# The experts' second bias added to landed results on GpSimd, and the order of four queues changed

## The diff under test

GpSimd adds `b2` (a float32 copy `b2s`, loaded once) to the landed `rp` of batch i+2 in turn i: tiles 0 and 1 ahead of the low parts of the attention output, tiles 2 and 3 behind them. In turns 1 to 6 TensorE leaves the two products with the bias out. In the merge of batches 0 and 1 they stay. Four queues are exchanged: GpSimd's addition of `bo` goes behind those additions and waits for the whole normalisation; ScalarE takes exponential 15 ahead of the eviction of values 2; VectorE takes two of the second maxima ahead of the last query; TensorE merges tiles 2 and 3 ahead of values 0.

```diff
--- before.py
+++ after.py
@@ -57,7 +57,7 @@
 SECOND_ROOMS = [("e_chosen", (0, 16 * KB), "a1_woh a1_wol"), ("e_xc1", (0, 16 * KB), "a1_xn a1_ath"),
                 ("e_inner", (0, 16 * KB), "a1_pr"),
                 ("e_inner", (16 * KB, 7600), "a1_mx a1_ident a1_kl a1_mpick a1_rs a1_rx"),
-                ("e_gt0", (0, 3 * X_SPAN), "a1_x"), ("e_gt0", (8 * KB, 8 * KB), "a1_bc"),
+                ("e_gt0", (0, 3 * X_SPAN), "a1_x"), ("e_gt0", (8 * KB, 8 * KB), "a1_bc a1_b2s"),
                 ("e_gt0", (16 * KB, 8 * KB + 32), "a1_vals a1_pick a1_mt a1_sums"),
                 ("e_gt0", (32 * KB + 32, 16 * KB), "a1_pvs a1_atl"), ("e_gt0", (56 * KB + 64, 8 * KB), "a1_ql"),
                 ("e_gt0", (64 * KB + 64, 64 * KB - 96),
@@ -561,7 +561,7 @@
         atl=([P, C, T], F32R), pvs=([P, C, T], F32), mt=([P, T], F32R), rs=([P, TQ], F32), rx=([P, TQ], F32R),
         xn=([P, NT, D], F32), x=([P, XS, NT, D] if route else [P, XS, X_SPAN // 4], F32), xr=([P, C, T], F32), mr=([P, 2 * T], F32), wch=([P, C, ES], F32R),
         wcl=([P, C, ES], F32R), bcol=([P, 1], F32), tie=([P, G], F32), lg=([P, T], F32), gmax=([P, GB], F32),
-        perm=([P, T], F32), chosen=([P, NT, ES], F32), bq=([P, C], F32), bo=([P, D], F32), b2h=([ES, D], F32R),
+        perm=([P, T], F32), chosen=([P, NT, ES], F32), bq=([P, C], F32), bo=([P, D], F32), b2h=([ES, D], F32R), b2s=([ES, D], F32),
         b2l=([ES, D], F32R), rp=([ES, NT, GT, D], F32), permb=([ES, T], F32R), sums=([S2, H, DK], F32),
         nstats=([P, NT, 6], F32), nmv=([P, NT, 2], F32), nmark=([P, 1], F32), nve=([P, NT], F32), nn=([P, 2, NT], F32))
     small = "ident mhalf gate part stats mv mark ve rstd"
@@ -577,7 +577,7 @@
         allot(late, "qh ql xth xtl woh wol pr ath atl pvs rs rx lg gmax perm chosen xn x")
         allot(turned_place, "mr")
     else:
-        allot(early, "wqh wql xth xtl rp xn permb b2h b2l bo x qh ql pvs woh wol pr ath atl kbd kl mpick vals pick bc mx "
+        allot(early, "wqh wql xth xtl rp xn permb b2h b2l bo x qh ql pvs woh wol pr ath atl kbd kl mpick vals pick bc b2s mx "
                      "mt rs rx sums bq " + small)
     wqh, wql, woh, wol, kl, mpick, kbd, v, pick, bc, mx, ident, mhalf, gate, part, stats, mv, mark, ve, rstd, qh, ql, \
         xth, xtl, pr, ath, atl, pvs, mt, rs, rx, xn, xs = (tile[n] for n in (
@@ -594,7 +594,7 @@
         raw_c = early.over(n_("raw_c"), [P, C, ES], n_("wcl"))
         sums = pick
     else:
-        bq, bo, b2h, b2l, rp, permb, sums = (tile[n] for n in "bq bo b2h b2l rp permb sums".split())
+        bq, bo, b2h, b2l, b2s, rp, permb, sums = (tile[n] for n in "bq bo b2h b2l b2s rp permb sums".split())
         b2 = early.over(n_("b2"), [ES, D], n_("b2l"))
     blank = xr[:, 0, :] if route else late.over(n_("blank"), [P, C * P], n_("bc"))[:, :]
     picks = blank[:, 0:C * S2].rearrange("p (c s) -> p c s", c=C)
@@ -625,6 +625,7 @@
         bo_in = sem(n_("bo_in"))
         bo_gated, bo_added, sums_done = sem(n_("bo_gated")), sem(n_("bo_added")), sem(n_("sums_done"))
         rp_in, permb_in = [sem(n_(f"rp_in{t}")) for t in range(NT)], sem(n_("permb_in"))
+        b2_in, rp_biased = sem(n_("b2_in")), sem(n_("rp_biased"))
 
     last_turn = lambda i: isinstance(i, int) and i == B - 1
     first_turn = lambda i: isinstance(i, int) and i == 0
@@ -872,6 +873,8 @@
             for q in range(4):
                 front.written(sp, q)
             load_output_weight(sp)
+            front.groups_read(sp, 3)
+            sp.dma_start(b2s[:, :], io["b2"]).then_inc(b2_in, 16)
 
         def store_normed(i):
             sp.dma_start(tokens(io["xn_out"][i - 1]), xn[:, :, :]).then_inc(xn_st, 16)
@@ -982,10 +985,19 @@
 
         def add_bias(j):
 
+            pool.wait_ge(normed, NT * (j + 1))
             for t in range(NT):
-                pool.wait_ge(normed, NT * j + t + 1)
                 pool.tensor_tensor(xs[:, place_of(j), t], xs[:, place_of(j), t], bo[:, :], ALU.add)\
                     .then_inc(bo_added, 1)
+
+        def add_experts_bias(j, ts):
+
+            if isinstance(j, int) and j == 2 and 0 in ts:
+                pool.wait_ge(b2_in, 16)
+            for t in ts:
+                pool.wait_ge(rp_in[t], 16 * GT * (j + 1))
+                for a in range(GT):
+                    pool.tensor_tensor(rp[:, t, a], rp[:, t, a], b2s[:, :], ALU.add).then_inc(rp_biased, 1)
 
         def weigh_sums(i):
 
@@ -1010,7 +1022,9 @@
                 pool.tensor_tensor(nn[:, 1, :], nve[:, :], mhalf[:, :], ALU.pow).then_inc(nrstd_done, 1)
             if merge and not last:
                 power(i + 1)
-                add_bias(i + 1)
+                pool.wait_ge(normed, NT * (i + 2))
+                if ahead_by(i, 2):
+                    add_experts_bias(i + 2, (0, 1))
             if merge and last:
                 for k, uses in WV:
                     pool.wait_ge(full[k], uses.n(B - 2, "q", 1) + 1)
@@ -1024,6 +1038,10 @@
                 pool.tensor_tensor(quarter(atl, q), quarter(pvs, q), f(quarter(ath, q)), ALU.subtract).then_inc(a_lo, 1)
             if route and ahead_by(i, 2):
                 first_norm(pool, i + 2, range(C))
+            if merge and ahead_by(i, 2):
+                add_experts_bias(i + 2, (2, 3))
+            if merge and not last:
+                add_bias(i + 1)
             if merge and last:
                 after[0].low_parts(pool, 0)
                 after[0].low_parts(pool, 1)
@@ -1032,7 +1050,7 @@
                 pool.wait_ge(full["m"], M.n(i, "sum", 0) + 1)
                 weigh_sums(i + 1)
 
-        turns(pool, turn, 3 if route else 1)
+        turns(pool, turn, 3 if route else 2)
         if route:
             power(B - 1)
 
@@ -1114,10 +1132,9 @@
             if merge and last:
                 after[0].transposed(act, None, (2, 3))
                 after[0].mixes_high(act, 0, 0, (0, 1))
-            for h in range(12, 15):
+            for h in range(12, 16):
                 exp(h)
             values(2)
-            exp(15)
             if tail:
                 second_norm(i, (2, 3))
             if first_turn(i):
@@ -1406,8 +1423,9 @@
             if not last:
                 queries(j, (1, 2))
                 maxima(i, 0)
+                maxima(i, 1, (0, 1))
                 queries(j, (3,))
-                maxima(i, 1)
+                maxima(i, 1, (2, 3))
                 maxima(i, 2)
             for t in range(NT):
                 k, uses = WV[t % 2]
@@ -1533,13 +1551,17 @@
                 pe.wait_ge(permb_in, 16 * (j + 1))
             pe.wait_ge(free[k], uses.n(i, "merge", t // 2))
             out, cols = bank[k], slice(t * P, (t + 1) * P)
-            pe.matmul(out[:, :], permb[:, cols], b2h[:, :], start=True, stop=False, skip_group_check=True)
-            pe.matmul(out[:, :], permb[:, cols], b2l[:, :], start=False, stop=False, skip_group_check=True)
-            pe.wait_ge(rp_in[t], 16 * GT * (j + 1))
+            biased = i is not None and not first_turn(i)
+            if biased:
+                pe.wait_ge(rp_biased, GT * (NT * (i - 1) + t + 1))
+            else:
+                pe.matmul(out[:, :], permb[:, cols], b2h[:, :], start=True, stop=False, skip_group_check=True)
+                pe.matmul(out[:, :], permb[:, cols], b2l[:, :], start=False, stop=False, skip_group_check=True)
+                pe.wait_ge(rp_in[t], 16 * GT * (j + 1))
             for a in range(GT):
                 col = t * P + a * G
                 last = pe.matmul(out[a * G:(a + 1) * G, :], f(permb[:, col:col + G]), rp[:, t, a, :],
-                                 start=False, stop=True, skip_group_check=True)
+                                 start=biased, stop=True, skip_group_check=True)
             last.then_inc(full[k], 1)
 
         def behind(pe, p):
@@ -1648,14 +1670,14 @@
                 merge_tile(i, i + 1, 0)
                 merge_tile(i, i + 1, 1)
             scores(i, i, 1)
+            if merging:
+                merge_tile(i, i + 1, 2)
+                merge_tile(i, i + 1, 3)
             values(0)
             if merge and last_:
                 pe.wait_ge(free["t"], TB.n(B - 2, "mt", 0) + 1)
                 pe.wait_ge(free["w"], W.n(B - 2, "o", 1) + 1)
                 after[0].transposes(pe, None, (0, 1))
-            if merging:
-                merge_tile(i, i + 1, 2)
-                merge_tile(i, i + 1, 3)
             scores(i, i, 2)
             values(1)
             if merge and last_:
```

## The program it belongs to

```python
inner = relu(einsum('bnesd,esdf->bnesf', permuted, W1) + b1)
result_permuted = einsum('bnesf,esdf->bnesd', inner, W2) + b2
result = einsum('bnesd,bntes->bntd', result_permuted, perm)
...
x = x + tanh(g_ffn[0]) * L0_ffn(layernorm(x))
x = x + tanh(g_xattn[1]) * L1_xattn(layernorm(x), ctx, ctx, mask)   # q + bq, ... , @ Wo.T + bo
x = x + tanh(g_ffn[1]) * L1_ffn(layernorm(x))
```

## The kernel as it stood

| | us |
|---|---|
| median of 3 runs (range) | 1412.66 (1412.23 to 1416.72) |
| the profiled execution: its own time, its span | 1413.93, 1412.0 |
| busy PE, DVE, ACT, POOL over the span | 1288.8, 896.0, 570.6, 439.0 |
| second attention, 914 to 962 us: PE, DVE, ACT, POOL busy of 48 | 45.96, 31.16, 15.92, 12.52 |
| granted TensorE clock there, share of full speed | 1.00 |
| first bias product of turn 5 and of turn 6 | 957.51, 1007.72 |
| in 860 to 1008 us: TensorE's maxima products (L1497) waited for VectorE | 1.9, 3 times |

### Its profile

How to read it: one execution, slowest core, us unless ns; L and a number is a source line. 1 busy time by engine, 2 the same in 40 slices (tenths; PEclk the granted TensorE clock), 3 DMA queues, 4 the chain that set the end, 5 groups by cost and what they waited for, 6 DMA issues and landing times.

```text
span 1412.0 us, 28174 instructions
## 1 busy us (share of the span) xinstructions
PE 1288.8 (91%) x10632; PEld 913.4 (65%) x10632; DVE 896.0 (63%) x1562; ACT 570.6 (40%) x1033; POOL 439.0 (31%) x362
## 2 busy tenths in 40 slices
PE   6998999999999788877899999999994899999997
PEld 5775777677667567413355665675672677777776
DVE  6964776777665556535466665675664577777762
ACT  3345434443444354443543243234234333333331
POOL 3221653355321100000461131133122644444440
PEclk9999999999999999988999999999997899999999
DMA  9757145422423586998973454256104211111100
GB/s 332 217 173 252 69 135 171 155 75 80 140 88 101 178 252 212 397 375 305 405 238 109 129 177 160 77 177 203 36 19 137 77 58 57 59 59 59 59 30 30
DMA packets 126083, 214.08 MB, mean 152 GB/s; under 512 B 27193, under 2 KB 48185, under 8 KB 121915
## 3 DMA queue, kind: packets, MB, share of 16 engines
q1 hardware_dynamic: 126011, 213.09, 44.9%
HBM read 130.18 MB, written 82.88 MB: 151 GB/s over the span
## 4 chain that ended last, share of the span: by engine, by line
PE 57%; issue 18%; DVE 8%; ACT 6%; DMA 5%; POOL 3%; SPq 3%; DVEq 0%; POOLq 0%; ACTq 0%
PE b L154 11%; PE b L156 10%; PE b L155 10%; PE b L1525 3%; PE b L1700 3%; PE b L1701 3%; PE b L1702 3%; PE b L1978 3%; DVE f_mix L2193 2%; PE b L1622 2%; SPq L669 2%; PE b L1630 2%; PE b L2011 2%; PE b L1497 2%; DMA s_rp<-e_xc 2%
## 5 line engine op out<-in xcount | busy, mean ns | idle before, releaser
L1095 ACT ACTIVATE a_pr<-b 120x512 f32<-120x512 f32 x256 | 133.8, 602 | 125.8 <-PE b L1525 125.8
L1286 DVE TENSOR_REDUCE a_mx<-b 128x4 f32<-128x480 f32 x256 | 151.9, 650 | 3.9 <-PE b L1497 3.8
L1024 POOL TENSOR_TENSOR a_atl<-a_pvs,a_ath 128x512 fp32r<-128x512 f32 x64 | 80.7, 1294 | 128.6 <-ACT a_ath L1139 128.6
L981 POOL TENSOR_TENSOR a_rstd<-a_ve,a_mhalf 128x4 f32<-128x4 f32 x16 | 16.2, 1012 | 308.4 <-DVE a_ve L1208 308.4
L1700 PE MATMUL b<-a_woh,a_ath 128*128 128x512 f32 x256 | 105.7, 413 | 5.0 <-POOL a_atl L1024 5.0
L154 PE MATMUL b<-a_xth,a_wqh 128*128 128x512 f32 x256 | 103.9, 406 | 0.0
L1701 PE MATMUL b<-a_wol,a_ath 128*128 128x512 f32 x256 | 102.5, 400 | 0.0
L1702 PE MATMUL b<-a_woh,a_atl 128*128 128x512 f32 x256 | 102.3, 400 | 0.0
L1423 DVE SCALAR_TENSOR_TENSOR a_x<-b,a_gate,a_x 128x512 f32 (+1 forms) x64 | 47.8, 747 | 85.4 <-PE b L1702 85.3
L156 PE MATMUL b<-a_xth,a_wql 128*128 128x512 f32 x256 | 101.2, 395 | 0.0
L155 PE MATMUL b<-a_xtl,a_wqh 128*128 128x512 f32 x256 | 101.1, 395 | 0.0
(11 more groups left out here) (233 smaller groups left out, 3153.6 us busy)
## 6 DMA issues: line engine op xcount, KB each, us to landing
a_rp<-s_rp SPq DMA_DIRECT2D x128, 256.0 KB, 4.5
s_x<-a_x SPq DMA_DIRECT2D x16, 1024.0 KB, 4.2
s_rp<-e_chosen SPq DMA_DIRECT2D x16, 1024.0 KB, 7.7
s_rp<-e_xc SPq DMA_DIRECT2D x16, 1024.0 KB, 8.6
a_xr<-in_x_t SPq DMA_DIRECT2D x8, 1024.0 KB, 6.7
a_x<-in_x SPq DMA_DIRECT2D x8, 1024.0 KB, 8.9
s_xn<-a_xn SPq DMA_DIRECT2D x8, 1024.0 KB, 4.7
e_xc<-s_xn SPq DMA_DIRECT2D x16, 512.0 KB, 6.3
```

The costliest lines, as they stand in the source:

```text
L1024: pool.tensor_tensor(quarter(atl, q), quarter(pvs, q), f(quarter(ath, q)), ALU.subtract).then_inc(a_lo, 1)
L1095: act.activation(pr[:, h % RING, :], bank[k][0:S2, :], ACT.Exp, scale=SCALE)\
L1286: dve.tensor_reduce(mx[:, t, :, r], bank[k][:, 0:HJ * S2].rearrange("p (a s) -> p a s", a=HJ), AX.X, ALU.max).then_inc(free[k], 1)
```

## Forecast, written ahead of the run

The prediction took TensorE, busy 45.96 of 48 us, to set turns 1 to 6 of the second attention. Its sum was 1412.7 - 14.6 - 7.3 - 3.5 = 1387.3, called 1388 us for small residues, range 1380 to 1400.

## Timing with the edit

New time over old: 0.9771, so faster.

The changed kernel takes 1381.96 us (median of 4, 1380.76 to 1382.79) against 1414.16 us (median of 4, 1412.23 to 1416.72) of the kernel before: a ratio of 0.9771, 95% interval 0.9750 to 0.9791, or 32 us less. The forecast was 1388 us, in a range of 1380 to 1400.

The account below looks back on a forecast made before the run.

Parts of the forecast that it names:

- Products left out: TensorE, turns 1 to 6 of the second attention: two full products fewer per tile save 2.4 us a turn, 14.6 us.
- Transposes' wait: Second attention: TensorE's 1.04 us wait for the normalised rows before the transposes vanishes in seven turns, 7.3 us.
- Exchanges on VectorE and ScalarE: Second attention: exchanging maxima and queries fills VectorE's 0.66 us wait, which holds TensorE's next maxima; 0.5 x 7 = 3.5 us.
- GpSimd's additions "cost nothing on the path": 16 GpSimd additions a turn, 21.7 us, bring its work to 34 us in a turn of 46, costing the path nothing.
- The rival in the forecast: GpSimd's chain outlasts the turn, holding value products or merges 5 to 7 us a turn: 1420 us; chance of slower 0.05.

## Afterwards

### Why the prediction was right in its sum and not in its terms

The forecast of 1388 us held, with 1382 measured, but by terms that missed in both directions, so that the sum came this close is partly luck. The main cause of the 32 us is that TensorE, which sets the turn, has less to do and waits less: turns 1 to 6 of the second attention fell from 50.2 to 45.6 us on average, 27.8 us in all, and the second attention began 4.5 us earlier. Term by term, from the timelines: 16.9 us for the products left out, 8.3 for the earlier merges (1.2 a turn, 1.0 in turn 0), 6.2 and 4.5 for the exchanges on VectorE and ScalarE in the second attention and ahead of it, less 5.3 that GpSimd's additions cost. That is 30.6 us of the 31.4 between the two profiled executions.

**Products left out: the mechanism right, the size too small.** The forecast took 0.66 us a tile, 2.4 us a turn, from first bias product to first result product. The timeline shows 2.92 us a turn (6.52 us for four tiles before, 3.60 after). Of these 0.11 belong to the new place of tiles 2 and 3, as they went from 3.31 to 3.20 us with the merges moved and the products kept; 2.81 us a turn and 16.9 in six are the products'. Beyond the two products of 0.23 us, the changes between the 128x128 and the 128x32 shape around them go as well: at such a change one product starts 0.33 us behind the one before it, and now eight result products of one tile follow eight of another without a break. The Trainium skill, "TensorEngine Tiling (Array Packing)", section "Key Properties", states that changing the tiling mode drains TensorE; the trace agrees in that a change costs time, 0.33 us against 0.23.

**Transposes' wait: right in size, with a useless half in its reason.** The forecast let TensorE's wait of 1.04 us for the normalised rows go because merges come earlier and because `bo` no longer runs beside the normalisation. The distance from the value products to the transposes fell from 2.08 to 0.97 us. But with the addition of bo put back ahead in the changed kernel, the normalisation took 3.86 us again, the transposes did not wait and the time was 1381.06 us. So only the merges' place counts there, though with `bo` ahead the rows are ready just 0.2 us before the transposes and not 2.1. With the earlier merges and the later `bo` alone the turn was 1.26 us shorter.

**Exchanges on VectorE and ScalarE: the largest miss.** The forecast gave them 0.5 us in seven turns of the second attention, 3.5 us. Two things were wrong: a turn of the second attention gained 0.9 us, and the lines stand in the function that both attentions run, while the first attention was left out of the sum. With the two exchanges alone the kernel took 0.9902 of the time before, 14.6 us less (interval 10 to 17). TensorE's product of the third maxima waited for VectorE in both attentions, 0.6 us at a time in the second and 0.4 in the first. The first attention's turns fell from 46.15 to 45.15. The first attention then ended some 9 us earlier: its last store of normed rows started at 486.5 to 488.1 us in three kernels without the exchanges and at 476.2 to 480.8 in four with both. At ScalarE's first write of `a_mt` in the second attention the mean lead is 7 us (689.1 against 695.9), with 4 to 6 us of scatter between kernels on either side; how much the experts between hand back can't be told from single profiles.

**GpSimd's additions "cost nothing on the path": wrong, by about 5 us.** The forecast weighed only whether GpSimd's chain fits the turn, and it does: 16 additions took 20.1 us and not 21.7, the chain ends 2 us ahead of the next turn's first merge product, and GpSimd then waits 9.9 us. What was missed is that GpSimd holds up VectorE. Two short VectorE operations on `a_rx`, 0.23 and 0.35 us alone, take up to 1.3 us each beside the additions, and TensorE's product that spreads their result waits for them, in three of turns 1 to 6 and up to 0.6 us. With the additions left out, every turn took 45.31 us, against 45.30 to 45.95. In turn 0 the wait was 1.98 us, where it was 1.13 in the kernel before and 0.26 with the additions left out. Behind it the granted clock of five microseconds averaged 0.72 and eight products started every 0.43 us, at the 1.2 GHz level; with the additions left out it was 1.00. Turn 0 took 54.97 us without the additions and 58.66 with them (57.98 in the kernel before), which ate the gain forecast for it.

The rival in the forecast, that GpSimd's chain outlasts the turn and costs 5 to 7 us a turn, did not come: the value and merge products waited for no sum and no addition.

**The parts do not simply add.** Alone, the bias on GpSimd gave 1.7 us a turn, the earlier merges with the later `bo` 1.26, the exchanges 0.9: 3.9 us. Together they give 4.6. With the bias alone the wait for the normalised rows grew from 1.04 to 1.6 us; the earlier merges take that wait away, so what the products save comes out whole only beside them. With the additions left out the turn is 4.9 us shorter, which is the products' 2.8, the 1.2 of the merges and the 0.9 of the exchanges.

### What to carry to other kernels

Before pricing an edit, list every stage that runs the edited lines: here a change of order, made in one function, ran in two attentions and was worth 14.6 us where 3.5 were forecast. Work left out of the engine that sets the pace also saves the changes of shape around it, but comes out whole only if the next wait in line goes too, so look for that wait in the same turn. When work goes to an idle engine, ask not only if it fits there, but which short operations of other engines on the path run beside it.

### What the runs showed of the hardware that was not expected

- A copy of 128x128 float32 and a two-input operation of VectorE, both from SBUF to SBUF, end with an instruction of GpSimd when they run beside its additions: 1.02 to 1.37 us for the copy in most turns (0.57 and 0.52 in two) and 1.25 to 1.28 for the other, where 0.23 and 0.35 are usual. The four pieces of the normalisation, one SBUF operand of 128x512 each, take 1.92 us alone and 3.83 to 3.90 beside GpSimd's addition of `bo`. VectorE's operations with one operand in PSUM show nothing: four of `a_xtl` took 2.48 us with and without additions beside them. The Trainium skill, "SBUF — State Buffer", section "SBUF: two separate sides", states that VectorE and GpSimd share a pair of ports as an exclusive lock, held for a whole instruction, for VectorE operations in a 2-port mode, or with two SBUF inputs beside a GpSimd instruction that reads SBUF. The trace agrees for the waits, with these numbers; which mode the copy ran in it does not show.
- Once the copy waited 10.94 us, across the rest of an unbroken run of GpSimd instructions 1.25 us apart, and ended within 0.1 us of its end. Why it was passed over there, and only for one instruction in the other turns, stays open. It was seen in one profiled run of the kernel with the bias alone; the other runs of that kernel were not profiled.
- A wait of TensorE of 1.98 us was followed within 1.5 us by a stretch of 3 us at the 1.2 GHz level. Earlier waits in that turn were 2.17, 1.53, 0.36 and 0.35 us. With the additions left out the turn had 1.92, 1.53, 0.36 and 0.34 us and then 0.26 in place of the 1.98, and the granted clock stayed at 1.00. Behind the wait of 10.9 us it was 0.50 from 740 to 750 us.
